# Softmax attention: the transposes of the probabilities become products with a diagonal of inverse row sums

### Which function is being tuned?

```python
def _L0_attn_a_ref(x, w_q, w_k, w_v, w_u, b_u):
    ...
    dot = jnp.einsum('bqhd,bkhd->bhqk', q, k)
    ...
    dot = jnp.where(causal, dot, jnp.asarray(-jnp.inf, dtype=dot.dtype))
    att = jax.nn.softmax(dot, axis=-1)
    out = jnp.einsum('bhqk,bkhd->bqhd', att, v).reshape(bs, n, h * hd)
    return out @ w_u + b_u
```

### What does the change do?

The row sums of each block and head are inverted as soon as they are there (VectorE, 128x1), GpSimd multiplies the identity by them into a 128x128 diagonal, and the transposes of the probabilities become matrix products of the probabilities with that diagonal. The widened sums, their transposes and the scaling of the outputs are dropped. The GpSimd work is cut into single operations that are spread over the slots.

```diff
-        rinv = sb("rinv", [P, BT, 2])
-        rinv_wide = sb("rinv_wide", [P, BT, 2, HD])
+        rinv = sb("rinv", [P, 2, 2])
+        diag = sb("diag", [P, 2, 2, P])
...
             def turn(j, u, i, h):
...
                 pe.wait_ge(exp_ready, EXP0 + 2 * s - 1 + h)
+                pe.wait_ge(diag_ready, 2 * s - 1 + h)
...
-                        last = nc.tensor.transpose(TP[n % 2][:, (k - a) * P:(k - a + 1) * P],
-                                                   probs[:, h, pi % 2, k * P:(k + 1) * P], ident[:, :])
+                        last = nc.tensor.matmul(TP[n % 2][:, (k - a) * P:(k - a + 1) * P],
+                                                probs[:, h, pi % 2, k * P:(k + 1) * P], diag[:, pi % 2, h, :],
+                                                start=True, stop=True)
...
-            def turn_rinv(pair, half):
-                pe.wait_ge(widened, pair + 1)
-                for k in range(GT):
-                    last = nc.tensor.transpose(S[half][:, (GT + k) * P:(GT + k + 1) * P],
-                                               rinv_wide[:, half * GT + k, :, :].rearrange("p h d -> p (h d)"), ident[:, :])
-                last.then_inc(rinv_turned, 1)
...
-            def scale_output(pair, half):
-                dve.wait_ge(rinv_turned, 2 * pair + half + 1)
-                dve.wait_ge(o_copied, 2 * pair + 1)
-                cols = slice(half * GC, (half + 1) * GC)
-                nc.vector.tensor_tensor(OT[:, cols], S[half][:, GC:], OT[:, cols], ALU.mult).then_inc(ot_scaled, 1)
...
-            def invert_sums(pair, par, exps):
-                dve.wait_ge(exp_ready, exps)
-                nc.vector.reciprocal(rinv[:, :, :], rowsum[:, par, :, :]).then_inc(rinv_ready, 1)
+            def invert_sum(s, h):
+                dve.wait_ge(exp_ready, EXP0 + 2 * s + h + 1)
+                if s >= 2:
+                    dve.wait_ge(diag_ready, 2 * (s - 2) + h + 1)
+                nc.vector.reciprocal(rinv[:, s % 2, h:h + 1], rowsum[:, s // BT % 2, s % BT, h:h + 1]).then_inc(rinv_ready, 1)
...
                             if h == 0 and j + u + i:
+                                invert_sum(s - 1, 1)
                                 copy_runs(j, u, i)
...
+                        invert_sum(s, 0)
                         route_dve(2 * j + u, i)
...
+            def spread(s, h):
+                pool.wait_ge(rinv_ready, 2 * s + h + 1)
+                pool.wait_ge(run_turned, ONE + 2 * (s // BT * EV_PAIR + ev_count(s % BT - 2)))
+                pool.nop(nofuse=True)
+                nc.gpsimd.tensor_scalar(diag[:, s % 2, h, :], ident[:, :], rinv[:, s % 2, h:h + 1], None, ALU.mult)\
+                    .then_inc(diag_ready, 1)
+                pool.wait_ge(diag_ready, 2 * s + h + 1)
...
-            def widen(pair):
-                pool.wait_ge(rinv_ready, pair + 1)
-                pool.nop(nofuse=True)
-                nc.gpsimd.tensor_copy(rinv_wide[:, :, :, :], rinv[:, :, :].unsqueeze(3).to_broadcast([P, BT, 2, HD]))\
-                    .then_inc(widened, 1)
-                pool.wait_ge(widened, pair + 1)
...
+            for pair in range(NP):
+                for i in range(BT):
+                    s = pair * BT + i
+                    if s:
+                        spread(s - 1, 1)
+                    if pair + 1 < NP:
+                        if i in (3, 4):
+                            split_q(pair + 1, i - 3)
+                        elif i >= 5:
+                            split_k(pair + 1, i // 7, i == 6 or i == 7)
+                    spread(s, 0)
+                    route_pool(pair, i)
+                    if pair + 1 < NP and i == 6:
+                        split_k(pair + 1, 1, 0)
```

More of the change, by code:

```diff
@@ L161, in dve_shift, with pool_normalise @@
             .then_inc(self.shift_ready, 1)
-    def pool_normalise(self, pool, b):
+    def pool_normalise(self, pool, b, tiles=range(BT)):
         pool.wait_ge(self.shift_ready, b + 1)
@@ L167, in pool_normalise @@
             pool.wait_ge(self.xn_stored, 16 * b)
-        for k in range(BT):
+        for k in tiles:
             t = b * BT + k
@@ L171, in pool_normalise @@
                                          ALU.mult, ALU.add).then_inc(self.normed, 1)
-        pool.wait_ge(self.normed, BT * (b + 1))
+        pool.wait_ge(self.normed, BT * b + tiles[-1] + 1)
     def sp_store_x(self, sp, b):
@@ L528, in attention_a @@
         o_copied = sem("o_copied")
-        widened = sem("widened")
-        rinv_turned = sem("rinv_turned")
-        ot_scaled = sem("ot_scaled")
+        diag_ready = sem("diag_ready")
         wu_loaded = [sem(f"wu_loaded{u}") for u in range(2)]
@@ L683, in _ @@
             pe.sem_inc(summed, ONE + 2)
-            pe.sem_inc(rinv_turned, 2)
             pe.wait_ge(pair_loaded[0], 16)
@@ L699, in scores @@
                 if i == GT and h == 0:
-                    pe.wait_ge(ot_scaled, 2 * (2 * j + u) + 2)
+                    route_banks_read(pe, 2 * j + u)
                 pe.wait_ge(exp_ready, EXP0 + 2 * s - 1 + h)
@@ L812, in _ @@
                             if kind == "y":
-                                pe.wait_ge(ot_scaled, 2 * (2 * j + u) + 1 + half)
+                                pe.wait_ge(o_copied, 2 * (2 * j + u) + half)
                                 pe.wait_ge(wu_loaded[1 - u], 16 * (j + 1))
@@ L816, in _ @@
                             pair_fill(kind, half, 1 - u, n, (2 * j + u + 1) // PAIRS)
-                        if i == 2 and j + u:
-                            route_banks_read(pe, 2 * j + u)
-                            turn_rinv(2 * j + u, 0)
                         if j + u + i:
@@ L822, in _ @@
                         scores(j, u, i, 1)
-                        if i == 2 and j + u:
-                            turn_rinv(2 * j + u, 1)
                         if j + u or i >= 2:
@@ L836, in _ @@
                 sum_values(J, 0, i)
-            for half in range(2):
-                turn_rinv(NP, half)
             pe.wait_ge(wu_loaded[1], 16 * (J + 1))
             for half in range(2):
-                pe.wait_ge(ot_scaled, 2 * NP + 1 + half)
+                pe.wait_ge(o_copied, 2 * NP + half)
                 pe.wait_ge(g_act, fills_done(NP - 1, BT, "act"))
@@ L847, in _ @@
             pe.wait_ge(exp_ready, EXP0 + 2 * BT * NP)
-            pe.wait_ge(ot_scaled, 2 * NP + 2)
             pe.wait_ge(pt_dve, ONE + NP * EV_PAIR + ev_count(-1))
@@ L993, in _ @@
             dve.sem_inc(pt_dve, ONE + M7)
-            dve.sem_inc(rinv_ready, 1)
-            dve.sem_inc(ot_scaled, 2)
             dve.wait_ge(cst_loaded, 32)
@@ L1142, in _ @@
             J = NP // 2
+            invert_sum(BT * NP - 1, 1)
             copy_runs(J, 0, 0)
-            invert_sums(NP, 1, EXP0 + 2 * BT * NP)
-            for half in range(2):
-                scale_output(NP, half)
             for half in range(2):
@@ L1174, in _ @@
         def _(pool):
-            def split(par, p):
-                for h in range(2):
-                    pool.wait_ge(part_act if h == 0 else part_dve, 3 * p + 1)
-                    pool.nop(nofuse=True)
[L1181 to L1190, removed]
@@ L1192, in route_pool, with split_q, split_k @@
-            def route_pool(pair):
+            def split_q(p, h):
+                pool.wait_ge(part_act if h == 0 else part_dve, 3 * p + 1)
+                pool.nop(nofuse=True)
+                nc.gpsimd.tensor_tensor(Q2[OTHER[h], p % 2, h, :], QT[OWN[h], :], Q2[OWN[h], p % 2, h, :].bitcast(F32),
+                                        ALU.subtract).then_inc(q_split, 1)
+                pool.wait_ge(q_split, 2 * p + h + 1)
+            def split_k(p, h, n):
+                pool.wait_ge(part_act if h == 0 else part_dve, 3 * p + 2)
+                pool.nop(nofuse=True)
+                nc.gpsimd.tensor_tensor(KL[(OWN, OTHER)[n][h], p % 2, h, :], KT[OWN[h], :],
+                                        KH[OWN[h], p % 2, h, :].bitcast(F32), ALU.subtract).then_inc(k_split, 1)
+                pool.wait_ge(k_split, 4 * p + 2 * h + n + 1)
@@ L1193, in route_pool @@
+            def spread(s, h):
+                pool.wait_ge(rinv_ready, 2 * s + h + 1)
+                pool.wait_ge(run_turned, ONE + 2 * (s // BT * EV_PAIR + ev_count(s % BT - 2)))
+                pool.nop(nofuse=True)
+                nc.gpsimd.tensor_scalar(diag[:, s % 2, h, :], ident[:, :], rinv[:, s % 2, h:h + 1], None, ALU.mult)\
+                    .then_inc(diag_ready, 1)
+                pool.wait_ge(diag_ready, 2 * s + h + 1)
+            def route_pool(pair, i):
                 b, r = pair // PAIRS - 1, pair % PAIRS
-                if b >= 0 and r == 2:
-                    route.pool_normalise(pool, b)
-                elif b >= 0 and r == 5:
+                if b >= 0 and r == 2 and i in (1, 2):
+                    route.pool_normalise(pool, b, range((i - 1) * GT, i * GT))
+                elif b >= 0 and r == 5 and i == 2:
@@ L1197, in route_pool @@
                     route.pool_chosen(pool, b)
```

(14 more changed lines are left out.)

### What did one profiled run look like?

How to read it: one execution, slowest core, us unless ns; L and a number is a source line. 1 busy time by engine, 2 the same in 40 slices (tenths; PEclk the granted TensorE clock), 3 DMA queues, 4 the chain that set the end, 5 groups by cost and what they waited for, 6 DMA issues and landing times. The chain is left out here.

```text
span 1759.2 us, 33752 instructions
## 1 busy us (share of the span) xinstructions
PE 1597.9 (91%) x12444; PEld 1235.9 (70%) x12444; DVE 1178.0 (67%) x2419; ACT 901.2 (51%) x1943; POOL 635.3 (36%) x381
## 2 busy tenths in 40 slices
PE   4799999999999999999999999999978997658799
PEld 2577777777777777777777777777656775446677
DVE  4466776667667766766776776677554685568567
ACT  2566666666666666666666666666431202123110
POOL 0633444334444333544433454433046002042700
PEclk8799999999999999999999999999997998958899
DMA  3000000000000000000000000000402000030201
GB/s 88 5 6 6 6 6 10 6 6 6 18 6 6 17 6 6 6 18 6 10 12 6 6 6 18 10 6 12 115 24 54 1 1 10 1 98 6 54 6 44
DMA packets 49533, 32.22 MB, mean 18 GB/s; under 512 B 11616, under 2 KB 48224, under 8 KB 49120
## 3 DMA queue, kind: packets, MB, share of 16 engines
q1 hardware_dynamic: 47072, 25.37, 5.4%
q0 software_dynamic: 2304, 4.72, 1.1%
HBM read 21.69 MB, written 8.39 MB: 17 GB/s over the span
## 5 line engine op out<-in xcount | busy, mean ns | idle before, releaser
L945 ACT ACTIVATE probs<-S,negmax 128x640 f32<-128x640 f32 (+7 forms) x512 | 379.6, 741 | 362.7 <-DVE negmax L1120 358.9
L1120 DVE TENSOR_REDUCE negmax<-S 128x1 f32<-128x640 f32 (+7 forms) x512 | 385.8, 754 | 250.3 <-PE S L707 229.8
L704 PE MATMUL S<-wide 128*128 128x512 f32 (+3 forms) x1536 | 401.2, 370 | 19.1 <-POOL wide L1188 14.2
L724 PE MATMUL TP<-ident,probs 128*128 128x128 f32 x2304 | 352.9, 280 | 16.1 <-ACT PT L912 12.6
L724 PEld LDWEIGHTS TP<-ident,probs 128*128 128x128 f32 x2304 | 253.5, 141 | 157.9 <-issue 94.3
L1188 POOL TENSOR_TENSOR wide<-KT,wide 64x1024 fp32r<-64x1024 f32 x128 | 311.7, 2435 | 104.1 <-ACT wide L895 89.3
L737 PE MATMUL O<-PT,V 128*64 128x128 f32 x4608 | 307.9, 278 | 0.0
L704 PEld LDWEIGHTS S<-wide 128*128 128x128 f32 x1536 | 253.6, 192 | 49.7 <-issue 25.6
L1051 DVE COPY PT<-TP 128x512 f32<-128x512 f32 (+3 forms) x384 | 201.5, 552 | 126.9 <-PE TP L724 124.8
L1181 POOL TENSOR_TENSOR wide<-QT,wide 64x1024 fp32r<-64x1024 f32 x64 | 151.8, 2372 | 353.0 <-ACT wide L895 324.8
L737 PEld LDWEIGHTS O<-PT,V 128*64 128x64 f32 x4608 | 246.3, 137 | 20.2 <-issue 5.4
(11 more groups left out here) (239 smaller groups left out, 1948.1 us busy)
## 6 DMA issues: line engine op xcount, KB each, us to landing
wqk<-wqk_in SPq DMA_DIRECT2D x34, 128.0 KB, 2.1
table<-xn_f SPq DMA_DIRECT2D x8, 512.0 KB, 3.4
w<-w_in SPq DMA_DIRECT2D x8, 512.0 KB, 8.6
wu<-wu_in SPq DMA_DIRECT2D x33, 64.0 KB, 2.0
X<-x_in SPq DMA_DIRECT2D x4, 512.0 KB, 6.0
table<-weights_f SPq DMA_DIRECT2D x8, 256.0 KB, 2.7
out<-X SPq DMA_DIRECT2D x8, 256.0 KB, 2.3
keylow<-keyrow_in SPq DMA_DIRECT2D x2, 512.0 KB, 6.2
```

Source lines behind the costliest of these rows:

```text
L704: nc.tensor.matmul(S[h][:, a * P:b * P], Q2[:, u, h, i * P:(i + 1) * P], part[:, u, h, a * P:b * P], start=part is KH, stop=part is KL and ...
L724: last = nc.tensor.transpose(TP[n % 2][:, (k - a) * P:(k - a + 1) * P], probs[:, h, pi % 2, k * P:(k + 1) * P], ident[:, :])
L945: nc.scalar.activation(probs[:, h, i % 2, 0:w], S[h][:, 0:w], ACT.Exp, bias=negmax[:, i % 2, h:h + 1], accum_out=rowsum[:, u, i, h:h + 1]) ...
L1120: nc.vector.tensor_reduce(out=negmax[:, i % 2, h:h + 1], in_=S[h][:, 0:(i + 1) * P], op=ALU.max, axis=AX.X, negate=True).then_inc(max_read ...
```

### How fast was the old version?

| | before |
|---|---|
| median of the runs | 1760.09 us |
| the profiled execution's own time | 1761.38 us |
| its span | 1759.2 us |
| TensorE matmul busy | 1597.9 us (91%) |
| VectorE busy | 1178.0 us (67%) |
| ScalarE busy | 901.2 us (51%) |
| GpSimd busy | 635.3 us (36%) |
| mean granted TensorE clock | 0.958 |

### Faster or slower?

Slower: a run takes 13.3% more time than it did.

The kernel after takes 1994.38 us (median of 4 runs, 1994.05 to 1996.77) against 1761.19 us before: 1.1332 times as long, 95% interval 1.1311 to 1.1353, or +233 us.

A forecast was written before the change was run, and what follows sets the result against it. The prediction took TensorE to set the pace in attention (392.8 us busy of 400): 1760 + 253 for added instructions - 29 for dropped transposes = 1984 us, less about 54 us absorbed idle time, gives 1930 us, range 1860 to 1990.

The forecast's parts named there:

- Two instructions for a product, one for a transpose: TensorE in attention: a float32 128x128 product takes two instructions, a transpose one, at nearly the same 0.11 to 0.12 us each.
- 253 us for the added instructions: TensorE: 2304 transposes of the probabilities become products, adding 2304 instructions at 0.110 us, +253 us.
- A third of the idle time ahead of the transposes, 54 us, would be filled: TensorE weight loads: some 154 us idle ahead of all 2304 transposes, a third absorbed, about 54 us.
- Dropped transposes, -29 us: TensorE: 256 transposes of the widened sums go, at 0.112 us each, -29 us.
- No new wait for the diagonals, as TensorE comes to each a slot later: GpSimd: 512 diagonals at 0.446 us fit its idle time; TensorE comes about a slot later, no wait added.
- Inversions balance the dropped scaling on VectorE: VectorE: the small new inversions about balance the dropped scaling, so no term was added.
- The written way to the other side: TensorE: diagonal product issued as one instruction, only the 29 us go, about 1731 us; chance of faster 0.03.

### Why was the prediction right in direction and too low?

The main cause of the measured +233 us is that each of the 2304 transposes of the probabilities became a float32 product, which TensorE takes as two instructions where a transpose is one, on an engine that was already busy 392.8 us in a stretch of 400. In the kernel before, with nothing changed but transposes into products by the identity, the time rose to 1999.43 us, +240 us; with every transpose only issued twice, it rose to 1975.58 us, +217 us. With the change whole but its products held to one instruction each, by a rounded float32 format, the kernel took 1812.08 us instead of 1994.38.

With each time set against the kernel before timed beside it, the steps are +240 us (products), -30 us (transposes of the widened sums and scalings dropped, inversions and diagonals added, no wait) and +23 us (wait for the diagonals): +233 us. They are the differences between four kernels that follow one another, so that they add up by construction, and each depends on the order in which they are taken. The prediction had 1930 us, range 1860 to 1990, and the measured 1994 lies above the range. Step by step:

- **Two instructions for a product, one for a transpose**: right. It was read from the projection of V, where four products showed as eight instructions, and after shows 4608 where there were 2304. The Trainium skill, "FP8 and Floating Point Precision", section "TensorE Precision Notes", says that a true float32 product makes four passes through the array; the trace shows two instructions, and no row here shows passes apart from instructions.
- **253 us for the added instructions**: too small. The prediction priced them at the pace of a transpose's load, 83.6/760 = 0.110 us, although its own row of a product had 0.98/8 = 0.1225 us; and it left the 2304 instructions that were there before at the old pace, when they turn into a product's too. After shows 565.1/4608 = 0.1226 us. In time that is 24 us, from 1975.58 us with doubled transposes to 1999.43 us with products; the matmul row grew by as much, from 601.4 to 624.5 us, and the loads' row by more, from 511.2 to 565.9 us.
- **A third of the idle time ahead of the transposes, 54 us, would be filled**: too much. A third of its 154 us is 51, but the larger fault is the row: the 154 us are idle time of the weight loads, while the matmul row of the kernel before had 16.1 us of idle time ahead of all 2304 transposes, and 7.2 us of any kind in the stretch of 400. Doubling the transposes should have added 253 us by the prediction's own price and added 217, so about 36 us were filled. The forecast net of 199 us (253 less 54) was thus 17 us short here and 24 us short by the pace: 41 of the 64 us by which it missed.
- **Dropped transposes, -29 us**: right, as a net figure. Without the wait for the diagonals, the kernel after with products by the identity took 1971.35 us, 28 us under the kernel before with the same products. The inversions and diagonals are still made there, and the scalings are gone too; what the transposes alone saved was not measured.
- **No new wait for the diagonals, as TensorE comes to each a slot later**: wrong, and the other 23 us. It was argued from GpSimd's idle time (178 us busy of 400) and from the slot in between, and not from what stands ahead on GpSimd's list. The diagonal of head 0 in slot 3 stands behind a subtraction of 2.36 us on the in-order list; its inverse was there at 698.15 us, it was made from 700.28 on, and TensorE's weight loads had waited 1.57 us, its matmuls 0.78 us. Without the wait, TensorE's idle time in a stretch of 400 us fell from 6.3 to 1.5 us. With transposes put back the same wait cost 32 us (1803.04 against 1770.60 us), more than the 23 us with products. A likely reason is that TensorE, with less to do, comes to the diagonals earlier: its idle time ahead of the transposes was 78.8 us, and 17.1 us ahead of the products.
- **Inversions balance the dropped scaling on VectorE**: by busy time no, 79.5 us against the 48.9 us (40.9 + 8.0) of the scalings and inversions before. With products it does not show in the time; VectorE was busy 237 us of 400 there. With transposes in place of products and no wait for diagonals the kernel was still some 10 us above before (1770.60 us), in spite of the dropped transposes; whether the inversions cause that stays open.

The written way to the other side, a product issued as one instruction giving 1731 us, did not happen in the change. When it was made to happen, by the rounded format, the time was 1812 us and not 1731: the 1731 had no term for the chain from row sum to diagonal, and TensorE then stood idle for 65.1 us ahead of the products, where it was 17.1 us with two instructions each. With plain transposes and the same chain the kernel took 1803.04 us.

### What carries over to other kernels?

Before a transpose becomes a product "that costs the same and scales as well", count instructions in the trace for an operation of the same kind and type: here a float32 product was two where a transpose was one, and 2304 of them were worth over 200 us against the 28 us that the change saved. Price a changed instruction at the rate of its new kind, and reprice the whole group, not only what is added. And a new small operation on an idle engine is not free if that engine works in order: look at what stands in front of it on the list, since its start, not its busy share, is what the consumer waits for.

### What did the runs show of the hardware?

A product in the rounded float32 format took one instruction, but its load was no faster than that of a float32 product's: 299.8/2304 = 0.130 us each, against 0.123 us for each of the two float32 instructions and 0.109 us for a transpose (250.4/2304, with transposes put back). So it saved by halving the number, not by a quicker instruction.

The diagonals, 128x128 from one tensor and one scalar per partition, took 650 ns on GpSimd in the mean (median 602, up to 1092), where the normalisation of the same shape with two scalars had 446 ns before the change.

VectorE and GpSimd slowed each other. In the timeline of after, VectorE's rounding copy of Q took 0.77 us where GpSimd was only finishing a diagonal, and 1.85 us where it began 1.07 us into GpSimd's subtraction of 2.36 us:
```profile
609.31 0.77 DVE L566 CAST wide<-QT 64x1024 fp32r<-64x1024 f32 x1
...
698.79 1.85 DVE L566 CAST wide<-QT 64x1024 fp32r<-64x1024 f32 x1
```

The slow copy ends at 700.64 us, 0.56 us after the subtraction. The diagonal that GpSimd began at 700.28 us, under the end of this copy, took 0.82 us where the median of the 512 is 0.60 us. The Trainium skill, "SBUF — State Buffer", section "SBUF: two separate sides", describes a port pair that GpSimd and some forms of VectorE instruction share as an exclusive lock, held for a whole instruction; the trace roughly agrees, as the copy is longer by 1.08 us where the subtraction had 1.29 us left to run. No run took this contention away by itself.
